# Four-layer graph network: TensorE's eight segment sums of a group placed after all of the next group's products

## The chip, the cores and the metric

The kernel runs on one core of a Trainium2 chip. The metric is the time of one execution on the device in microseconds (us), taken as the median of several runs. One further execution was recorded by the hardware profiler; its instructions, waits and clock are what the profile shows. Its span runs from the first to the last instruction.

## What is computed

There are 100,000 nodes with 16 features each and 50,000 edges sorted by target. Four layers follow each other, each of the form `x = x + layer(relu(layernorm(x)))`:

```python
h = jnp.maximum(_layernorm(x, axis=-1), 0.0)
x = x + _L0_gnn_ref(h, edge_index, edge_weight, ...)     # gathered row times a scalar of the edge
h = jnp.maximum(_layernorm(x, axis=-1), 0.0)
x = x + _L1_gnn_ref(h, edge_index, edge_attr_2, ...)     # 16 products x_j @ w[k], weighted by 16 basis values of the edge
h = jnp.maximum(_layernorm(x, axis=-1), 0.0)
x = x + _L2_gnn_ref(h, edge_index, edge_attr_8, ...)     # two edge-conditioned products, one per direction, plus h @ Wr + bias
h = jnp.maximum(_layernorm(x, axis=-1), 0.0)
x = x + _L3_gnn_ref(h, edge_attr_8, node_vec1, ...)      # tensor product of row and edge, silu; then the same on the nodes
```

In each layer a row of `h` is gathered for every edge, a message is made of it with a small matrix product and the edge's attributes, and the messages are added up per target node (`segment_sum`).

## The kernel before

The edges lie in 448 columns of 128; eight columns make a group, so each layer has 56 groups. A loop goes round a ring of four groups (`RING = 4`, 14 rounds), its first round written out ahead of it. Layers are numbered 0 to 3. The program of every engine is written out by hand; semaphores alone tie the engines together, and each engine does its instructions in the order in which they stand.

For a group g the work in layers 1 and 2 is as follows.

- **GpSimd** gathers eight times 128 rows of `table` into `rows` (L452), up to four groups ahead. SyncE fetches the edge records (L359) after it has stored the finished group four back (L365).
- **ScalarE** makes the weights of the sums, `at_lo`: eight Abs (L730) and one Relu over all of them (L740); in layer 1 also the edge's basis (`hats`, L736 and L743). It may overwrite the buffer (two of them, by turns) once TensorE has done all eight sums of group g-2: that is the wait at L728. Then it copies the transposed rows out of PSUM into `featT` (L762 in layer 1; L759 in layer 2, twice, with gain and shift). In layer 2 it also moves the rows for the root term (L750, L767).
- **TensorE** transposes the rows (L577; in layer 2 also those of the root term, L556), and makes four products of `featT` with constant weights (`product`, L550), 512 columns wide in layer 1 and 288 in layer 2. They are called p0 to p3 below. There are two PSUM buffers for them (`psP`), so p2 must wait until VectorE has consumed p0, and p3 until p1 is consumed (L549). In layer 2 the root products follow (L566). The eight sums (`sums`, L541) are made one group late: those of group g-1 stand in the program of group g, in two halves of four, S0-3 and S4-7, each 224 columns wide. They need `at_lo` and `spread` of group g-1 and room in `psK`, that is, VectorE must have used what group g-2 left there.
- **VectorE** multiplies each product with the edge's values straight out of PSUM (L1128 in layer 1, L1141 in layer 2; called m0 to m3), reduces (L1133; L1149 in layer 2 after the root products), spreads the messages over 14 columns (L1085), and then runs the eight sums of group g-1 one after the other into a running total (`run`, L1103). In layer 2 it then adds the root term to x (L1185, L1187). Then the next group begins.

All matmuls are float32 and appear in the profile as two records each: a "x4" of L550 is two products, a "x8" of L541 is four sums.

Before the change TensorE's order in a group is: transpose, p0, p1, S0-3 of the preceding group, p2, p3, root products (layer 2), S4-7 of the preceding group. Layer 0 has no products at all, and layer 3 has two, p0 and p1, so that nothing stands between the halves there.

Of the kernel before, what the change touches and what calls it, by code (L numbers as in the profile page):

```python
# [72 lines left out]
def build_gnn(nc, x_in, src_in, dst_in, attr2_in, attr8_in, attr8_rev_in, ew_in, w0_in, slw_in, w1_in,  # L73
# [10 lines left out]
    with ctx:  # L84
# [407 lines left out]
        def _(pe):  # L492
# [23 lines left out]
            for l in range(4):  # L516
                e = ed[l]
                if l == 1:
                    pe.wait_ge(expanded, 1)
                if l == 1:  # L520
                    parts = [(0, W1[:, m * 512:(m + 1) * 512]) for m in range(4)]
                elif l == 2:
                    parts = [(s, W2[s][:, q * 288:(q + 1) * 288]) for s in range(2) for q in range(2)]
                elif l == 3:
                    parts = [(0, W3[:, m * 512:(m + 1) * 512]) for m in range(2)]
                else:
                    parts = []
                n = len(parts)

                def sums(i, k, half, first=False):  # L530

                    q = i * RING + (k - 1)
                    par = (k - 1) % 2
                    if half == 0:
                        pe.wait_ge(e["spread"], q + 1)
                        pe.wait_ge(e["lo"], q + 1)
                    if not first:
                        pe.wait_ge(e["run"], q * G + (4 * half + 4 - G))
                    for t in range(4 * half, 4 * half + 4):
                        o = t // 2 * 512 + t % 2 * BW  # L540
                        nc.tensor.matmul(psK[:, o:o + BW], at_lo[par][:, t * P:(t + 1) * P],  # L541
                                         spread[par][:, t * BW:(t + 1) * BW], start=True, stop=True)\
                            .then_inc(e["summed"], 1)

                def product(i, k, m, first):
                    g = i * RING + k
                    s, w = parts[m]
                    if m >= 2 or not first:
                        pe.wait_ge(e["used"], g * n + (m - 1))  # L549
                    nc.tensor.matmul(psP[m % 2][:, 0:w.shape[1]], featT[:, s * P:(s + 1) * P], w,  # L550
                                     start=True, stop=True).then_inc(e["prod"], 1)

                def root_rows(i, k):
                    pe.wait_ge(root_s["rows"], i * RING + (k + 1))
                    for b in range(BLOCKS[k][1]):
                        nc.tensor.transpose(psT[:, 256 + b * P:256 + (b + 1) * P], rootH[:, b * P:(b + 1) * P],  # L556
                                            ident[:, :])

                def root_products(i, k, first):
                    g = i * RING + k  # L560
                    pe.wait_ge(root_s["rowsS"], g + 1)
                    if not first:
                        pe.wait_ge(root_s["added"], g)
                    for b in range(BLOCKS[k][1]):
                        for s in range(2):
                            kk = nc.tensor.matmul(psR[:, b * P:(b + 1) * P],  # L566
                                                  rootT[:, (2 * s + b) * P:(2 * s + b + 1) * P],
                                                  Wroot[s], start=s == 0, stop=s == 1)
                    kk.then_inc(root_s["sums"], 1)

                def group(i, k, first=False, second=False):
                    g = i * RING + k
                    if l:
                        pe.wait_ge(gath[k], i * GATHERED + (PAST_GATHERED[l] + GATHERED))
                        if l == 2:
                            root_rows(i, k)
                        nc.tensor.transpose(psT[:, (k % 2) * P:(k % 2 + 1) * P], rows[k][:, :], ident[:, :])\  # L577
                            .then_inc(e["bandT"], 1)
                        pe.wait_ge(e["bandS"], g + 1)
                        product(i, k, 0, first)  # L580
                        product(i, k, 1, first)
                    if not first:
                        sums(i, k, 0, second)
                    for m in range(2, n):
                        product(i, k, m, first)
                    if l == 2:
                        root_products(i, k, first)
                    if not first:
                        sums(i, k, 1, second)

                for k in range(RING):
                    group(0, k, k == 0, k == 1)
                with pe.Fori(1, ROUNDS) as i:
                    for k in range(RING):
                        group(i, k)
                sums(ROUNDS, 0, 0)
                sums(ROUNDS, 0, 1)
                if l == 1:
                    pe.wait_ge(late_in, LATE)
                    nc.tensor.matmul(psR[:, 0:256], mlinT[0:D, :], upd[0:D, :], start=True, stop=True)\  # L600
                        .then_inc(w4_psum, 1)
                    pe.wait_ge(w4_ready, 1)
# [686 lines left out]
```

## Time and profile before

| | us |
|---|---|
| median of 3 runs | 4611.29 (4608.29 to 4612.12) |
| profiled execution, its own time | 4606.3 |
| span of the profiled execution | 4604.4 |
| TensorE matmul busy | 2142.7 (47%) |
| VectorE busy | 2958.1 (64%) |
| ScalarE busy | 1169.5 (25%) |
| GpSimd busy | 2842.6 (62%) |
| mean granted TensorE clock | 0.714 of full speed |

The shares are averages over stages of very different kinds: sorting of the edges, four edge stages, and a node stage before and after each. The edge stage of layer 1 runs from about 1743 to 2509 us of the span, that of layer 2 from about 2670 to 3390, that of layer 3 from about 3519 to 4137. What bounds one of these stages is read from the chain of work inside it and from its waits, not from the shares.

### The profile page before, as it was taken

The page shows a single profiled execution, that of the slowest core. Times are in us where ns is not written, and L with a number is a line of the kernel's source. Part 1 is how long each engine was busy: PE and PEld are TensorE (multiplying, and loading weights), DVE is VectorE, ACT ScalarE, POOL GpSimd, SP SyncE. Part 2 cuts the span into 40 slices and gives each one's busy share as a digit, 9 for nine tenths or more (in the row PEclk, how much of TensorE's full clock was granted, in tenths as well). Part 3 has the DMA queues.
Part 4 walks back from the last instruction along what each step waited for, and adds up shares of the span by engine and source line. Part 5 has one row for each costly group of instructions (what it writes and reads, how often), then busy time and mean ns, then how long its engine had stood idle before and what let it go on. Part 6 is the DMA issues. An engine that isn't in the chain of part 4 may idle for free.

```text
span 4604.4 us, 36046 instructions
## 1 busy us (share of the span) xinstructions
PE 2142.7 (47%) x6770; PEld 1438.3 (31%) x6770; DVE 2958.1 (64%) x4329; ACT 1169.5 (25%) x2942; POOL 2842.6 (62%) x2799
## 2 busy tenths in 40 slices
PE   1100025455200005666665056666632666658998
PEld 1100014444200003343443045555521444443443
DVE  8890026666460006878777967777766777768998
ACT  1010013333310003333332334444412333320110
POOL 4877777777777776555553055555513766745676
PEclk7555556777655557777777577877766888879999
DMA  5010013333520002222222222222232323241010
GB/s 166 7 46 24 8 37 110 103 111 102 88 92 5 5 5 58 72 81 72 75 78 80 87 66 83 84 85 81 84 103 91 98 92 99 93 94 29 26 32 24
DMA packets 200402, 319.82 MB, mean 69 GB/s; under 512 B 83899, under 2 KB 166699, under 8 KB 199972
## 3 DMA queue, kind: packets, MB, share of 16 engines
q1 hardware_dynamic: 112848, 265.61, 16.2%
q0 software_dynamic: 82368, 21.64, 6.0%
q10 hardware_dynamic: 5140, 32.09, 1.8%
q14 instruction: 34, 0.27, 0.0%
q8 instruction: 12, 0.20, 0.0%
HBM read 66.90 MB, written 252.21 MB: 69 GB/s over the span
## 4 chain that ended last, share of the span: by engine, by line
PE 29%; ACT 12%; issue 8%; POOL 5%; DVE 5%; SPq 2%; DMA 1%; ACTq 0%; POOLq 0%; DVEq 0%
PE psX L550 14%; PE psK L541 13%; ACT work L730 8%; POOL work L485 4%; ACT work L740 2%; ACT hats L736 1%; ACT natD L759 1%; PE psX L566 1%; DVE natS L1239 1%; SPq L395 1%; POOL rows L452 1%; SPq L396 1%; DVE work L1231 0%; DVE work L1103 0%; ACT natD L762 0%
## 5 line engine op out<-in xcount | busy, mean ns | idle before, releaser
L452 POOL DMA_INDIRECT rows<-table,rec x1792 | 1694.2, 945 | 1253.5 <-issue 540.5
L541 PE MATMUL psK<-work 128*128 128x224 f32 x3584 | 961.5, 429 | 646.2 <-DVE work L1085 361.3
L541 PEld LDWEIGHTS psK<-work 128*128 128x128 f32 x3584 | 859.9, 244 | 858.4 <-issue 493.1
L730 ACT ACTIVATE work<-iota,rec 128x128 f32<-128x128 f32 x1792 | 547.6, 388 | 1955.2 <-PE psK L541 1301.7
L550 PE MATMUL psX<-natD 128*128 128x512 f32 (+1 forms) x1120 | 702.2, 769 | 663.3 <-ACT natD L762 439.8
L1103 DVE SCALAR_TENSOR_TENSOR work<-work,keep,psK 128x224 f32<-128x224 f32 x1792 | 799.7, 446 | 238.6 <-DVE work L1103 45.4
L550 PEld LDWEIGHTS psX<-natD 128*128 128x128 f32 x1120 | 287.1, 273 | 875.2 <-issue 820.2
L434 POOL DMA_INDIRECT edges_by_dst<-natD,pos x391 | 440.3, 1126 | 184.8 <-issue 126.7
L434 POOL DMA_INDIRECT edges_by_src<-natS,pos x391 | 407.0, 1041 | 127.3 <-issue 127.3
L1085 DVE TENSOR_TENSOR work<-at_hi,psX 128x1792 f32<-128x1792 f32 x224 | 452.3, 2019 | 6.1 <-ACT psX L772 0.3
L642 PE MATMUL psX<-natD,work 128*128 128x512 f32 x784 | 377.5, 613 | 11.3 <-ACT work L808 1.0
L577 PE MATMUL psX<-ident,rows 128*128 128x128 f32 x168 | 47.8, 284 | 692.8 <-DMA rows<-table,rec 692.7
L485 POOL TENSOR_TENSOR work<-natS 128x512 f32<-128x512 f32 x196 | 248.0, 1275 | 175.7 <-DVE natS L1239 175.7
L1112 DVE TENSOR_TENSOR psX<-rows,rec 128x128 f32<-128x128 f32 x56 | 16.8, 300 | 456.4 <-DMA rows<-table,rec 456.4
L1239 DVE TENSOR_TENSOR natS<-psX,h 128x1024 f32<-128x1024 f32 x196 | 240.8, 1229 | 43.1 <-PE psX L642 43.1
L740 ACT ACTIVATE work<-work,one 128x1024 f32<-128x1024 f32 x224 | 256.3, 1144 | 5.5
L1121 DVE TENSOR_TENSOR natD<-hats 128x128 f32<-128x128 f32 x56 | 16.3, 291 | 370.6 <-ACT hats L743 369.7
L577 PEld LDWEIGHTS psX<-ident,rows 128*128 128x128 f32 x168 | 24.0, 143 | 701.2 <-issue 530.6
L1128 DVE TENSOR_TENSOR natD<-psX,natD 128x512 f32<-128x512 f32 x224 | 149.9, 689 | 105.2 <-PE psX L550 98.2
L642 PEld LDWEIGHTS psX<-natD,work 128*128 128x128 f32 x784 | 135.9, 190 | 239.6 <-DVE natS L1239 131.1
L1231 DVE TENSOR_REDUCE work<-work 128x64 f32<-128x512 f32 x196 | 201.7, 1031 | 0.0
L1141 DVE TENSOR_TENSOR natD<-psX,rec 128x288 f32<-128x288 f32 x224 | 97.1, 453 | 127.8 <-PE psX L550 126.3
(142 smaller groups left out, 1879.4 us busy)
## 6 DMA issues: line engine op xcount, KB each, us to landing
scan<-work SPq DMA_DIRECT2D x224, 896.0 KB, 3.8
rows<-table,rec POOLq DMA_INDIRECT x1792
table<-h ACTq DMA_DIRECT2D x28, 896.0 KB, 3.6
work<-scan SPq DMA_DIRECT2D x168, 112.0 KB, 2.0
rec<-edges_by_dst SPq DMA_DIRECT2D x112, 84.0 KB
natD<-scan SPq DMA_DIRECT2D x56, 112.0 KB, 2.0
edges_by_dst<-natD,pos POOLq DMA_INDIRECT x391, 2.1
edges_by_src<-natS,pos POOLq DMA_INDIRECT x391
```

Of the source, the lines that this page charges most:

```text
L434: pool.indirect_dma_start(out=rec_by[s].ap(), out_offset=bass.IndirectOffsetOnAxis(ap=pos[s][0:n, u:u + 1], axis=0), in_=nat[0:n, u * F:(u ...
L452: pool.indirect_dma_start(out=rows[k][:, u * D:(u + 1) * D], out_offset=None, in_=table.ap(), in_offset=bass.IndirectOffsetOnAxis(ap=rec[k ...
L485: nc.gpsimd.tensor_tensor(hf, w[:, :, 0:8, :], w[:, :, 8:16, :], ALU.add).then_inc(up["half"], 1)
L541: nc.tensor.matmul(psK[:, o:o + BW], at_lo[par][:, t * P:(t + 1) * P], spread[par][:, t * BW:(t + 1) * BW], start=True, stop=True)\
L550: nc.tensor.matmul(psP[m % 2][:, 0:w.shape[1]], featT[:, s * P:(s + 1) * P], w, start=True, stop=True).then_inc(e["prod"], 1)
L642: k = nc.tensor.matmul(psQ[q % 2][:, j * 512:(j + 1) * 512], rt[:, b * P:(b + 1) * P], W4[:, m * 512:(m + 1) * 512], start=True, stop=True)
L730: a = S.activation(at_lo[par][:, t * P:(t + 1) * P], iota1[:, :], ACT.Abs, bias=field(l, k, LO[ORDER[l]])[:, t, :])
L740: S.activation(at_lo[par], at_lo[par], ACT.Relu, scale=-1.0, bias=one[:, :]).then_inc(e["lo"], 1)
L1085: V.tensor_tensor(spread[par].rearrange("p (u c f) -> p u c f", c=BC, f=D), v3(at_hi[par][:, :], BC)[:, :, :, None].to_broadcast([P, G, BC ...
L1103: V.scalar_tensor_tensor(acc[par][:, t * BW:(t + 1) * BW], was, keep[s][:, bass.ds(q * G + t, 1)], psK[:, o:o + BW], ALU.mult, ALU.add).th ...
L1231: k = V.tensor_reduce(v3(tD[:, 64 * q:64 * q + 64]), products(q)[1].rearrange("p u i k -> p u k i"), AX.X, ALU.add)
L1239: V.tensor_tensor(v3(wide[q % DEEP]), v3(psQ[q % 2]), bc(h[:, bass.ds(c * CW + 64 * q, 64)]), ALU.mult).then_inc(up["used"], 1)
```

## The change

In `group` of TensorE's program, the four products of a group (in layer 2 also its root products) are issued one after the other, directly after the transposed rows have been copied; then both halves of the preceding group's sums are issued together. Nothing else is altered: the same instructions, waits, buffers and operands on all engines.

```diff
                         pe.wait_ge(e["bandS"], g + 1)
-                        product(i, k, 0, first)
-                        product(i, k, 1, first)
+                        for m in range(n):
+                            product(i, k, m, first)
+                        if l == 2:
+                            root_products(i, k, first)
                     if not first:
                         sums(i, k, 0, second)
-                    for m in range(2, n):
-                        product(i, k, m, first)
-                    if l == 2:
-                        root_products(i, k, first)
-                    if not first:
                         sums(i, k, 1, second)
```

## Rows read from the trace of the kernel before

**Rows 1.** The page: the chain that ended last, by engine and line.
```profile
PE psX L550 14%; PE psK L541 13%; ACT work L730 8%; POOL work L485 4%; ACT work L740 2%; ACT hats L736 1%; ACT natD L759 1%; PE psX L566 1%; DVE natS L1239 1%; SPq L395 1%; POOL rows L452 1%; SPq L396 1%; DVE work L1231 0%; DVE work L1103 0%; ACT natD L762 0%
```
**Rows 2.** Three edge stages: length, busy PE, PEld, DVE, ACT, POOL, granted clock, DMA.
```profile
1743.00:2509.00 766.00, 499.88 (x1402) 309.44 (x1402) 608.60 (x892) 258.00 (x826) 415.11 (x439) 0.76 0.24 74
...
2670.00:3390.00 720.00, 485.14 (x1882) 406.91 (x1883) 527.38 (x999) 300.07 (x774) 415.04 (x440) 0.79 0.27 80
...
3519.00:4137.00 618.00, 395.05 (x1176) 265.83 (x1176) 461.08 (x727) 224.20 (x608) 414.60 (x439) 0.81 0.33 92
```
**Rows 3.** Waits in layer 1's edge stage: total us, times, longest.
```profile
ACT work L730 <- PE psK L541: 481.5, 54, 9.1
...
POOL rows L452 <- DMA rec<-edges_by_src: 192.6, 51, 4.6
```
**Rows 4.** Waits in layer 2's edge stage.
```profile
ACT work L730 <- PE psK L541: 397.0, 54, 8.1
```
**Rows 5.** The chain inside layer 1, TensorE's part of one group: start, us, what.
```profile
1832.91 3.78 PE psX L550 x4
1836.69 1.80 PE psK L541 x8
1838.49 1.72 PE psX L550 x4
1840.21 1.53 PE psK L541 x8
...
1846.45 0.12 issue
```
**Rows 6.** TensorE in layer 1, slices of 0.8 us: busy, granted clock, DMA.
```profile
2136.20:2137.00 0.80, 0.80 (x3) 0.50 0.08 5
2137.00:2137.80 0.80, 0.80 (x5) 0.68 0.44 154
```
**Rows 7.** Layer 1's timeline, from m3 of one group to m0 of the next.
```profile
2126.98 0.69 DVE L1128 TENSOR_TENSOR natD<-psX,natD 128x512 f32<-128x512 f32 x1 [0.17 <-PE psX L550]
...
2133.37 3.77 PE L550 MATMUL psX<-natD 128*128 128x512 f32 x4 [4.81 <-ACT natD L762]
...
2137.06 1.29 DVE L1128 TENSOR_TENSOR natD<-psX,natD 128x512 f32<-128x512 f32 x2
```
**Rows 8.** The chain inside layer 2, four groups in a row.
```profile
3040.87 1.23 PE psX L550 x4
...
3053.16 2.29 PE psX L550 x4
3055.45 2.99 PE psK L541 x8
...
3066.70 2.28 PE psX L550 x4
...
3079.85 2.28 PE psX L550 x4
3082.13 2.01 PE psK L541 x8
...
3086.00 1.53 PE psK L541 x8
...
3092.07 1.23 PE psX L550 x4
```
**Rows 9.** Layer 2's timeline: p0 with p1, then m0 with m1, of two groups.
```profile
2938.46 1.23 PE L550 MATMUL psX<-natD 128*128 128x288 f32 x4 [4.22 <-ACT natD L759]
...
2941.30 0.81 DVE L1141 TENSOR_TENSOR natD<-psX,rec 128x288 f32<-128x288 f32 x2
...
2950.76 2.28 PE L550 MATMUL psX<-natD 128*128 128x288 f32 x4 [4.16 <-ACT natD L759]
...
2953.65 0.82 DVE L1141 TENSOR_TENSOR natD<-psX,rec 128x288 f32<-128x288 f32 x2
```
**Rows 10.** The page's groups: spreading the messages on VectorE (line, engine, count | busy, mean ns).
```profile
L1085 DVE TENSOR_TENSOR work<-at_hi,psX 128x1792 f32<-128x1792 f32 x224 | 452.3, 2019 | 6.1 <-ACT psX L772 0.3
```

## The prediction

> **What bounds the kernel now.** I read the chain that ended last first: products (L550, with 14%) and sums (L541, with 13%) are its two largest pieces, and ScalarE's Abs (L730, 8%) comes next [rows 1]. The reader is to see that these are the lines of the edge stages, and that VectorE, which has the larger busy share, hardly stands in the chain. Next come the stages one by one. The edge stages of layers 1 and 2 are 766 and 720 us long; TensorE is busy for 500 and 485 of them and VectorE for 609 and 527 [rows 2]; neither fills its stage, so the bound is a loop through several engines. The waits give its missing link: ScalarE stands for 481.5 us in layer 1 and 397.0 us in layer 2 before the first Abs of a group, released by TensorE's sums, 54 times each [rows 3, 4]. So the loop of a group is: last sum of group g-2, eight Abs and the Relu, copy of the transposed rows, p0 of group g, the rest of TensorE's burst, last sum of group g-1, and on to the next Abs.
>
> The chain inside layer 1 shows that burst without a gap: p0 and p1 3.78 us, S0-3 1.80, p2 and p3 1.72, S4-7 1.53, after which 1846.45 + 0.12 = 1846.57 is the next p0, 13.66 us after the last one [rows 5]. The first 3.78 us are at 1.2 GHz: the slice that ends at 2137.0 has a granted clock of 0.50, the next one 0.68 [rows 6], and p0 began at 2133.37 [rows 7]. So the rise to 2.4 GHz comes some 4 us into an unbroken burst. Layer 2 is a loop of the same kind with one more feature. Four starts of p0 in a row lie 12.29, 13.54, 13.15 and 12.22 us apart, 51.20 us in all, and then the pattern repeats (3040.87 and 3092.07 have the same 1.23 us) [rows 8]. In the first of these four p0 and p1 take 1.23 us, in the three others 2.28 or 2.29; S0-3 takes 2.99 us in one and 2.01 in another [rows 8]. So two cycles are short because of the clock: in one the burst starts at 2.4 GHz, in the other the rise comes early.
>
> **The change, part by part.** *Where it acts.* Layer 0 has no products, and layer 3 has only p0 and p1, after which both halves already stand together. Layers 1 and 2, 112 of 224 groups, are reordered. No instruction and no transfer is added or removed.
>
> *The sums move behind the products.* The loop ends with the last sum, before and after. A burst has the same 8.8 us of work in layer 1, so the order inside it costs nothing in itself as long as TensorE doesn't wait inside it. What the change takes away is a cover: between p1 and p2 lay S0-3, in which VectorE did m0, and likewise m1 before p3. p2 now stands directly behind p1 and has to wait for m0. What is queued behind that wait is p3, the root products, all eight sums, and the next transpose; who waits for them is ScalarE's next Abs. So each us of waiting there is a us on the loop.
>
> *When m0 comes.* VectorE's work from m3 of one group to m0 of the next has no wait on TensorE that matters: 2126.98 to 2137.06, 10.08 us [rows 7]. After the change p3 (and so m3) is done earlier against the last sum, which starts the next cycle, by the length of S0-3, 1.53 us where it runs at 2.4 GHz as S4-7 does now [rows 5]. In layer 1 m0 begins 3.69 us after p0 now [rows 7]; it will begin 3.69 - 1.53 = 2.16 us after p0 and end 0.69 later, at 2.85, while p1 ends at 3.77 [rows 7]. The cover is still there, with 0.9 us to spare; without it the loss would be what m0 lasts beyond p1. p3 is closer: m1 can begin only when p1 is complete, lasts 0.69, and p2 lasts 0.86 (half of 1.72 [rows 5]) at 2.4 GHz; with 0.12 us from a released wait to the start [rows 5] the gap is between 0 and some 0.15 us per group, 0 to 8 us over 56 groups. I take 2 us, close to the lower end: the two product pairs in question run partly at 1.2 GHz, which makes p2 longer than m1.
>
> In layer 2, by the same working, m0 begins 2953.65 - 2950.76 = 2.89 us after p0 in a group that starts at 1.2 GHz, so 1.36 after the change, and ends 0.41 later (half of 0.82) at 1.77; p1 ends at 2.28 [rows 9]. No wait there. In a group that starts at 2.4 GHz m0 would begin 2941.30 - 2938.46 - 1.53 = 1.31 and end 1.72 us after p0, but p1 ends at 1.23 [rows 9]. There TensorE stands: 0.49 us, 0.12 for the release [rows 5], and the loading of the weights; the trace shows no such restart inside a burst, the nearest being the release of p0. I put it at 0.6 to 0.9 us. One group in four starts so, 14 in all: 8 to 13 us.
>
> *What the delay does to the clock.* A direct loss of 8 to 13 us is not the end of it, since the two short cycles are short because of where their start falls. A start that falls later can lose the fast stretch: then 12.29 or 12.22 becomes like its neighbours, 13.54 and 13.15, whose mean is 13.34. That is 1.05 or 1.12 us for each. One short cycle in four lost costs 14 x 1.1 = 15 us, both cost 30. It can also go the other way: later starts in cold groups have the clock rise earlier in their burst and win time back, to nothing lost at all. So layer 2 lies between 0 and +30. I take +22, one short cycle lost wholly and the other by half: it is the fast start itself that the pause of up to 0.9 us spoils, by most of its 1.05 us, and its follower is moved by it.
>
> *Other queues.* ScalarE's Abs wait for the eighth sum, which stays last. SyncE stores a group after VectorE's last `run`, which keeps its place in VectorE's queue. GpSimd is busy 415 of 766 and of 720 us [rows 2] and waits 192.6 us in layer 1 for edge records [rows 3]; it gathers groups ahead, so its slack takes up a us. VectorE's `run` needs the sums S0-3 after m3 (0.69 us [rows 7]), a reduce and the spread (2.02 us [rows 10]), 2.7 us or more after p3; TensorE has them 1.53 us after p3 [rows 5], and S4-7 another 1.53 us later, while VectorE does the first four steps of `run`. So no new wait arises there. VectorE gets p2 earlier than now, but it isn't late in this loop, so that gives nothing.
>
> *Sum.* +2 (layer 1) +22 (layer 2) = +24 us. Against the profiled execution: 4606.3 + 24 = 4630.3. The median of the runs is 5.0 us above the profiled execution (4611.3), so I forecast 4635.
>
> **A rule of the Trainium skill against the change.** Rows 8 and 9 show a burst's start at either level of the clock, and a new pause inside a burst only in the groups that start fast. The Trainium skill, "TensorE: Matmul & The Clock Gate", section "A second HAM failure mode: psum-queue depth-cycling", says that a kernel whose matmul groups are parted by small pauses for PSUM buffers pays again and again for the clock's fall and rise. By that rule layer 2 would stand nearer to its upper end; no row of before shows a pause inside a burst, so it is not shown here.
>
> **The rivals.**
> *No change.* The clock takes the delay back. For it: layer 1's cycle is 13.66 us [rows 5], and layer 2's four cycles come back after 51.20 us with the same split [rows 8], as if start and clock hold each other; a shorter slow stretch in the next cold burst then repays a late start. Against it: the fast start is lost all the same. Time: 0 to +8 us, 4611 to 4619.
> *A larger loss.* m0 becomes late in every group of layer 2 and the clock never gets a fast or early start: all cycles like the longest, 13.54 in place of 12.80, 56 x 0.74 = +41 us, and with up to 8 in layer 1 +49: 4652 to 4660. For it: the cover of 0.5 us in the cold groups (2.28 - 1.77) is thin. The rule of the Trainium skill above would make this of it.
> *Faster.* The starts of layer 2 come to lie so that a third one of four is short: 14 x (13.34 - 12.25) = 15 us less, 4596. It decides from the point at which the later start of one group still falls into the fast stretch that its predecessor left. For it: products done in one go may hold the clock up for longer. Against it: TensorE's work in a burst is the same and its idle time between bursts, over 4 us, is unchanged [rows 9].
> That the change doesn't act is excluded by the order of the queue.
>
> **How the numbers follow.** Forecast (+9 to +35 us) 0.52; no change 0.30; larger loss 0.10; faster 0.08. A measurement of this kernel can tell some 0.2%, 9.2 us, from no change. Faster by more than that 0.08, within 0.30, slower 0.62. The range goes from the no-change case to the middle of the larger loss: 4608 to 4656.
>
> **What would show it.** In the profile after: p0 to p3 in one piece and a row of sixteen L541 records behind them in layers 1 and 2; layer 1's cycle still near 13.7 us; in layer 2 a new wait of L550 for m0 (L1141) of 0.5 to 0.9 us where p0 and p1 run at 2.4 GHz; fewer bursts that start fast, and a mean cycle of 13.0 to 13.4 in place of 12.80; ScalarE's wait before Abs longer by the same sum; layers 0 and 3 as before. I am wrong if layer 1's cycle moves, if p2 waits in groups that start at 1.2 GHz, or if layer 2's starts keep their 51.20 us.

## The result, and the profile after

The median after is 4618.3 us (4611.4 to 4626.1), the median before, measured beside it, 4609.6 us (4603.8 to 4614.7): a ratio of 1.0019, with an interval of 1.0013 to 1.0026. That is 8.7 us slower, 6 to 12 by the interval, and just under the 9.2 us that were set as the least change to be told from none. The forecast was +24 us: the direction is right and the time lies in the range, but the size is nearly three times too large. That the range holds the time is owed to its lower end, which was taken from the rival "no change"; the forecast's own bounds, +9 to +35, just miss it.

The profiled execution after takes 4619.0 us, its span 4617.1. In the code after, the lines below the edit have numbers three lower: the multiplies m0 to m3 are L1125 (layer 1) and L1138 (layer 2), Abs is L727, the copy of the transposed rows L759 (layer 1) and L756 (layer 2), `run` L1100. Products (L550), root products (L566) and sums (L541) keep theirs.

The chain that ended last, on the page after, answers to [rows 1]:

```profile
PE psX L550 15%; PE psK L541 11%; ACT work L727 7%; POOL work L485 4%; ACT work L737 2%; PE psX L566 1%; POOL rows L452 1%; ACT hats L733 1%; ACT natD L756 1%; DVE natS L1236 1%; SPq L395 1%; SPq L396 1%; DVE work L1100 1%; DVE work L1228 0%; ACT natD L759 0%
```

The products have gained a percent of the chain and the sums have lost two: the products now stand first in the burst, so they take more of its part at 1.2 GHz (in layer 1 p0 to p3 take 5.76 us of a burst in place of 3.78 + 1.72 = 5.50, as its chain below and [rows 5] show). The edge stages of layers 1 to 3 (columns as in [rows 2]):

```profile
1744.00:2510.00 766.00, 500.41 (x1402) 299.43 (x1402) 613.68 (x892) 258.03 (x826) 414.90 (x439) 0.75 0.25 74
2672.00:3402.00 730.00, 493.93 (x1885) 398.18 (x1884) 535.66 (x1001) 300.04 (x774) 415.34 (x439) 0.77 0.27 79
3530.00:4150.00 620.00, 395.56 (x1176) 265.48 (x1176) 461.38 (x727) 224.22 (x608) 414.58 (x440) 0.81 0.33 92
```

Only layer 2 has grown noticeably, and its granted clock has gone from 0.79 to 0.77. Measured between the first and the last transpose of its 56 groups (L577), layer 1 went from 740.5 to 741.8 us, layer 2 from 699.4 to 711.7, and layer 3, which the change doesn't touch, from 597.2 to 598.7 (over all kernels here that leave layer 3 as it was it lies between 593.3 and 600.4). So the loss in the profiled execution is 12.3 us in layer 2 and little besides.

The waits of layer 1, which answer to [rows 3] (total us, times, longest), and below the "..." those of layer 2, which answer to [rows 4]:

```profile
ACT work L727 <- PE psK L541: 483.2, 54, 9.0
...
POOL rows L452 <- DMA rec<-edges_by_src: 193.0, 51, 4.9
...
ACT work L727 <- PE psK L541: 409.9, 54, 8.9
...
PEld psX L550 <- DVE natD L1138: 48.1, 107, 1.1
...
PE psX L550 <- DVE natD L1138: 2.9, 5, 0.6
```

ScalarE waits 1.7 us longer before Abs in layer 1 and 12.9 us longer in layer 2, the same 12 us as the stage. The last line is new: the matmuls of p2 and p3 stand for VectorE's multiplies, but only five times in the 56 groups, 2.9 us in all; of the 48.1 us for which their weight loads stand (the line above it) the rest holds up no matmul. The five are the bursts that still start at 2.4 GHz. One of them in the timeline of layer 2 (start, length, engine and line, idle time before it and what ended that):

```profile
3046.74 1.23 PE L550 MATMUL psX<-natD 128*128 128x288 f32 x4 [4.22 <-ACT natD L756]
...
3048.05 0.81 DVE L1138 TENSOR_TENSOR natD<-psX,rec 128x288 f32<-128x288 f32 x2
...
3048.55 2.29 PE L550 MATMUL psX<-natD 128*128 128x288 f32 x4 [0.59 <-DVE natD L1138]
```

p0 and p1 take the 1.23 us of [rows 9], m0 begins 3048.05 - 3046.74 = 1.31 us after p0, then TensorE stands for 0.59 us until m0 is done, and p2 and p3 follow at 1.2 GHz (2.29 us). The chain of layer 2 around this burst, to be held against [rows 8] (start, length, what):

```profile
3048.06 0.45 DVE natD L1138
3048.51 0.04 issue
3048.55 2.29 PE psX L550 x4
3050.84 1.71 PE psX L566 x8
3052.55 4.16 PE psK L541 x16
...
3061.18 3.89 PE psX L550 x8
3065.07 0.89 PE psX L566 x8
3065.97 3.04 PE psK L541 x16
...
3073.49 4.22 PE psX L550 x8
...
3086.14 4.20 PE psX L550 x8
```

m0 stands in the chain in the first burst only; in the three behind it p0 to p3 are one piece. This burst starts at 3046.74 and the next at 3061.18, a cycle of 14.44 us; the two behind it are 12.31 and 12.65 long. In the chain the same burst comes back at a distance of twelve groups:

```profile
2734.63 2.29 PE psX L550 x4
...
2891.55 2.29 PE psX L550 x4
```

From 2734.63 to 2891.55 are 156.9 us, from there to 3048.55 again 157.0. So four groups of 51.20 us [rows 8] have become twelve groups of 157.0, where three times 51.20 would be 153.6: 13.08 us a group in place of 12.80. One burst in twelve runs p0 and p1 at 2.4 GHz now, one in four before; the burst behind it has only its first pass at 2.4 GHz (3.89 us for p0 to p3, against 4.22 in the next).

Layer 1's chain, which answers to [rows 5]:

```profile
1835.36 5.76 PE psX L550 x8
1841.12 3.04 PE psK L541 x16
...
1849.00 5.76 PE psX L550 x8
1854.77 3.04 PE psK L541 x16
```

Products and sums are two pieces without a gap, 8.80 us together, and the next burst starts 13.64 us later, as before.

### The profile page after: what moved, and what is told of

The parts are those of the page before. It is cut to its first block, busy times and chain, and to the rows that moved or that the text cites. A ratio compares the mean times of both kernels' runs of the same rounds, so it can differ in the third digit from the quotient of the medians.

```text
span 4617.1 us, 36046 instructions
## 1 busy us (share of the span) xinstructions
PE 2156.9 (47%) x6770; PEld 1422.7 (31%) x6770; DVE 2970.9 (64%) x4329; ACT 1169.5 (25%) x2942; POOL 2840.6 (62%) x2799
## 4 chain that ended last, share of the span: by engine, by line
PE 29%; ACT 12%; issue 9%; POOL 5%; DVE 5%; SPq 2%; DMA 1%; ACTq 0%; POOLq 0%; DVEq 0%
PE psX L550 15%; PE psK L541 11%; ACT work L727 7%; POOL work L485 4%; ACT work L737 2%; PE psX L566 1%; POOL rows L452 1%; ACT hats L733 1%; ACT natD L756 1%; DVE natS L1236 1%; SPq L395 1%; SPq L396 1%; DVE work L1100 1%; DVE work L1228 0%; ACT natD L759 0%
## 5 line engine op out<-in xcount | busy, mean ns | idle before, releaser
L541 PE MATMUL psK<-work 128*128 128x224 f32 x3584 | 874.2, 406 | 639.4 <-DVE work L1082 358.9
L550 PE MATMUL psX<-natD 128*128 128x512 f32 (+1 forms) x1120 | 739.7, 827 | 677.3 <-ACT natD L759 447.3
L727 ACT ACTIVATE work<-iota,rec 128x128 f32<-128x128 f32 x1792 | 547.6, 388 | 1966.5 <-PE psK L541 1316.0
L541 PEld LDWEIGHTS psK<-work 128*128 128x128 f32 x3584 | 800.3, 228 | 772.2 <-issue 460.4
L1100 DVE SCALAR_TENSOR_TENSOR work<-work,keep,psK 128x224 f32<-128x224 f32 x1792 | 799.8, 446 | 236.6 <-DVE work L1100 45.4
L550 PEld LDWEIGHTS psX<-natD 128*128 128x128 f32 x1120 | 302.6, 296 | 991.0 <-issue 816.8
L577 PE MATMUL psX<-ident,rows 128*128 128x128 f32 x168 | 47.6, 283 | 687.9 <-DMA rows<-table,rec 687.8
L577 PEld LDWEIGHTS psX<-ident,rows 128*128 128x128 f32 x168 | 23.9, 142 | 696.0 <-issue 531.0
L1125 DVE TENSOR_TENSOR natD<-psX,natD 128x512 f32<-128x512 f32 x224 | 155.0, 692 | 100.1 <-PE psX L550 93.4
L1138 DVE TENSOR_TENSOR natD<-psX,rec 128x288 f32<-128x288 f32 x224 | 102.0, 457 | 108.4 <-PE psX L550 106.8
```

The lines of the kernel that those rows point to most:

```text
L727: a = S.activation(at_lo[par][:, t * P:(t + 1) * P], iota1[:, :], ACT.Abs, bias=field(l, k, LO[ORDER[l]])[:, t, :])
L1100: V.scalar_tensor_tensor(acc[par][:, t * BW:(t + 1) * BW], was, keep[s][:, bass.ds(q * G + t, 1)], psK[:, o:o + BW], ALU.mult, ALU.add).th ...
```

## The experiments

The theory: all of the loss is layer 2's, it comes from the wait of p2 for m0 in bursts that start fast, and what that wait costs is settled by the clock. The rivals: a loss in layer 1 or in the queue order as such; a plain sum of delays, without a clock that answers.

**One layer at a time.** `l1_only` has the new order in layer 1 alone, `l2_only` in layer 2 alone; the other layer keeps the old one.

```diff
-                        for m in range(n):
+                        for m in range(n if l in (1,) else 2):      # l2_only: (2,)
...
+                    if l not in (1,):
+                        for m in range(2, n):
+                            product(i, k, m, first)
```

> The new order in layer 1 alone; layer 2 keeps the order of before. Theory (the loss is a wait for m0 in layer 2's bursts that start at 2.4 GHz): 0 to +3 us against before, layer 1's cycle still 13.65 us. Rival (the small wait of p3 for m1 in layer 1 adds up): +4 to +8 us, cycle 13.72 to 13.8.

> The new order in layer 2 alone; layer 1 keeps the order of before. Theory: the whole of the measured loss, +6 to +12 us, layer 2's mean cycle about 13.0 in place of 12.7 to 12.8, with bursts that start fast in one of twelve groups in place of one of four. Rival (the loss is layer 1's): 0 to +4 us.

Measured: `l1_only` 4606.4 against 4608.7 us, ratio 0.9996 (0.9987 to 1.0005); `l2_only` 4619.5, ratio 1.0025 (1.0014 to 1.0035). In `l2_only` layer 2 lasts 713.4 us between its first and last transpose, with the same pause and long cycle every twelve groups. The order costs nothing in layer 1; the whole loss is layer 2's.

**A cover put back.** `root_cover` is the kernel after, with layer 2's root products, which don't wait for m0, between p1 and p2. The sums stay behind all products.

```diff
                         for m in range(n):
+                            if l == 2 and m == 2:
+                                root_products(i, k, first)
                             product(i, k, m, first)
-                        if l == 2:
-                            root_products(i, k, first)
```

> The changed kernel, with layer 2's root products moved between p1 and p2; the sums stay together at the end, in both layers. Root products need nothing of m0 and last 0.5 to 0.9 us at 2.4 GHz. Theory (p2's wait of 0.75 us for m0 in the fast bursts is the cause): the wait is filled, layer 2's cycle goes back to 12.80 and fast starts to one in four; time within 4 us of before. Rival (it is the sums being made in one piece, or VectorE getting p2 and p3 at another time): the loss stays, +6 to +12 us.

Measured: 4602.0 against 4608.7 us, ratio 0.9988 (0.9979 to 0.9997). Four burst starts in its chain:

```profile
2845.04 2.28 PE psX L550 x4
2847.32 1.71 PE psX L566 x8
2849.03 1.85 PE psX L550 x4
...
2858.39 2.28 PE psX L550 x4
...
2871.47 2.28 PE psX L550 x4
...
2885.13 2.05 PE psX L566 x8
```

The starts are 13.35 and 13.08 us apart, the burst whose root products start at 2885.13 is again one with 2.4 GHz in p0 and p1, and four cycles make 51.2 us as in the kernel before. That burst in the timeline:

```profile
2883.64 1.23 PE L550 MATMUL psX<-natD 128*128 128x288 f32 x4 [4.22 <-ACT natD L756]
...
2885.13 2.05 PE L566 MATMUL psX<-natD 128*128 128x128 f32 x8 [0.26 <-DVE x L1182]
...
2885.54 0.81 DVE L1138 TENSOR_TENSOR natD<-psX,rec 128x288 f32<-128x288 f32 x2
...
2886.97 1.76 PE L550 MATMUL psX<-natD 128*128 128x288 f32 x4
```

m0 ends later here than in the kernel after, some 2.35 us after p0 in place of 1.77, and yet p2 doesn't wait for it: the root products fill the time (0.89 us at 2.4 GHz, 1.71 at 1.2). They aren't free of VectorE altogether; in the fast burst shown they stand 0.26 us for its addition of the last root term to x (L1182). With the cover the fast starts and the time came back. The sums' place isn't the cause; the missing cover is. The kernel is 5.5 us faster than before by the ratio, a little outside the 4 us that were expected; in the profiled executions 2.0 us lie in the first five groups of layer 2, and for the rest no run shows a cause. Moving the root products also takes away VectorE's waits for them ahead of its reduce (42.6 us in layer 2 of the kernel after, none listed here). This run alone doesn't part that from the cover; the next pair does, since it puts off m0 and leaves the root products where they are.

**More work ahead of m0.** Two more VectorE comparisons, 0.27 us each, whose results nobody reads, stand ahead of m0 in layer 2: in the kernel before (`dose_before`) and after (`dose_after`).

```diff
                         columns(i, k)
+                        for r in range(2):
+                            V.tensor_tensor(v3(spare[:, r * G * BC:(r + 1) * G * BC], BC), ..., ALU.is_equal)
                         for m in range(4):
```

> The kernel before, with two more VectorE instructions of 0.27 us each (copies of the one at L1080, into unused tiles) ahead of m0 in layer 2, so that m0 comes 0.54 us later. Theory: the sums S0-3 between p1 and p2 cover it. In a burst that starts at 1.2 GHz m0 would end 2.89 + 0.54 + 0.41 = 3.84 us after p0, in one that starts at 2.4 GHz 3.79, and S0-3 ends there at 5.3 and 4.1 us. Layer 2's cycle stays at 12.80 us, the time within 4 us of before. Rival (VectorE's own work is part of layer 2's bound, so that each of 56 groups pays 0.54 us): +30 us.

> The changed kernel with the same two VectorE instructions ahead of m0 in layer 2. Theory: without the sums as cover m0 is late in every burst: in those that start at 1.2 GHz it ends 1.77 + 0.54 = 2.31 us after p0, and p2, free at 2.08, waits to about 2.6. Layer 2's cycle rises by 0.6 us or more over 12.80, +30 to +50 us against before, at least twice the change's own loss. Rival (only fast bursts wait, and the clock takes the rest back): +10 to +20 us.

Measured: `dose_before` 4611.2 against 4608.6 us, ratio 1.0004 (0.9994 to 1.0014), layer 2's mean cycle 12.80 as before; `dose_after` 4633.6, ratio 1.0054 (1.0037 to 1.0071), mean cycle 13.36 (mean cycles here and below: between the transposes of a layer's thirteenth and fifty-fourth group). The records of the two comparisons last 0.27 us each, but m0 comes only 0.37 us later, as a burst of `dose_after` shows (L1142 is m0 there):

```profile
3055.06 0.46 DVE L1136 TENSOR_TENSOR spare<-iota,rec 128x112 f32<-128x112 f32 x2
3055.43 0.82 DVE L1142 TENSOR_TENSOR natD<-psX,rec 128x288 f32<-128x288 f32 x2
```

With S0-3 as cover this delay cost nothing; without it it cost some 16 us on top of the change's own loss. Products that start at 1.2 GHz now wait as well: p2 starts up to 2.38 us after p0 instead of 2.08. The mechanism holds. The size, +25 us (17 to 33 by the interval), lies between the theory's +30 to +50, which had counted 0.54 us for the delay, and the rival's +10 to +20.

**A delay ahead of the burst.** ScalarE gets one (`act_delay`) or two (`act2_before`, `act2_after`) small copies of 0.24 us ahead of the copy that p0 waits for, in layer 1, where each lies on the loop. The 0.24 us are the length of a copy's record; in the chain one copy takes 0.15 us (`act_delay`) and two take 0.29 (`act2_before`):

```profile
2009.41 0.15 ACT spare L765
```

```profile
2012.64 0.29 ACT spare L765 x2
```

Summed plainly, that is 56 x 0.15 = 8 us or 56 x 0.29 = 16 us, less than the 13 to 27 us that the rivals below had taken from the record's length.

```diff
+                        if l == 1:
+                            for r in range(1):                      # act2: range(2)
+                                S.activation(spare[:, r * 64:(r + 1) * 64], iota1[:, 0:64], ACT.Copy)
                         a = S.activation(featT[:, 0:P], ps, ACT.Copy)
```

> The kernel before, with one more ScalarE instruction (a copy of 128x64 into an unused tile, some 0.25 to 0.3 us) ahead of the copy of the transposed rows in layer 1, which is on the loop. Theory (in layer 1 the clock's rise and the start of the burst hold each other, so that a later start is paid back by a shorter stretch at 1.2 GHz): layer 1's cycle stays at 13.65 us and the time within 4 us of before. Rival (the loop is a plain sum of its pieces): +0.25 to +0.3 us in each of 56 groups, +14 to +17 us.

> The kernel before with two such extra ScalarE instructions (measured at 0.24 us each) ahead of the copy of the transposed rows in layer 1. Theory (start and clock rise hold each other): still paid back, layer 1's cycle 13.65 us, time within 5 us of before. Rival (the first 0.24 us was the end of what is paid back, or the loop is a plain sum): +0.24 to +0.48 us per group, +13 to +27 us.

> The changed kernel with the same two instructions in layer 1. Theory: the later a burst starts, the earlier in it comes the rise to 2.4 GHz, so p1 and p2 get shorter and p2 and p3 run into their waits for m0 and m1, which the sums no longer cover: layer 1's cycle goes above 13.65 us, to 14.0 to 14.5, and the time to +25 to +55 us against before. So the change has used up slack in layer 1 that its own time doesn't show. Rival (layer 1's order has no part in it): layer 1 stays at 13.65 us and the time at the change's own +5 to +13 us.

Measured: `act_delay` 4607.3 against 4608.7 us, ratio 1.0000 (0.9991 to 1.0009); `act2_before` 4606.0 against 4606.8, ratio 0.9999 (0.9990 to 1.0009); `act2_after` 4615.0, ratio 1.0021 (1.0011 to 1.0030), which is the change's own loss. Layer 1's edge stage in these three, in this order (columns as in [rows 2]):

```profile
1743.00:2509.00 766.00, 490.85 (x1400) 303.69 (x1398) 609.12 (x893) 263.82 (x874) 412.58 (x437) 0.78 0.24 74
```

```profile
1743.00:2509.00 766.00, 484.84 (x1394) 297.83 (x1395) 606.40 (x887) 273.67 (x935) 414.86 (x438) 0.82 0.24 73
```

```profile
1743.00:2509.00 766.00, 482.38 (x1385) 284.92 (x1385) 609.68 (x882) 274.34 (x938) 418.50 (x441) 0.86 0.24 73
```

ScalarE is busy 6 and 16 us longer than in [rows 2], yet the cycle stays at 13.65 to 13.68 us, because TensorE is busy 9, 15 and 17 us less at a clock of 0.78, 0.82 and 0.86 in place of 0.76. 8 and 16 us would be ratios of 1.0018 and 1.0035, outside both intervals. A later start is paid for by a shorter part at 1.2 GHz. For `act2_after` I had expected that the cover lost in layer 1 would show; it doesn't. p3 does start late there, but only slightly (the two passes of p2 start 3.40 and 3.83 us after p0, the first of p3 4.35, some 0.1 us late), and the clock pays for that too. The rival was right.

**A clock that can't answer.** Four 512-wide products of constants into the product buffer, which is free then, fill TensorE's idle time behind the row transpose in layers 1 and 2, in the old order (`warm_before`) and in the new one (`warm_after`). Their results are overwritten.

```diff
+                        if l in (1, 2):
+                            if not first:
+                                pe.wait_ge(e["used"], g * n - 1)
+                            for _ in range(4):
+                                nc.tensor.matmul(psP[0], ident[:, :], W1[:, 0:512], start=True, stop=True)
                         pe.wait_ge(e["bandS"], g + 1)
```

> The kernel before, with four more matmuls of constants, 512 columns wide, into the free product buffer after the transposed rows of every group of layers 1 and 2; they run while ScalarE prepares the next burst, 3.4 of its 4.5 to 5.0 us at 2.4 GHz, and their results are overwritten by p0. Theory: with TensorE busy in the pause every burst starts at 2.4 GHz; then VectorE's loop is the bound (from m3 to the next m0 10.08 us in layer 1, and m0, p2, p3 behind each other 2.9 us): cycles of about 13.0 us in layer 1 and 11.6 in layer 2, -80 to -120 us. Rival (the extra matmuls only delay p0): slower by up to 100 us.

> The changed kernel with the same four matmuls. Theory: p2 now waits for m0 in every group, as all bursts start fast, but VectorE's loop is the bound in both orders, so it is as fast as the kernel before with the same matmuls: cycles 13.0 and 11.6 us, -80 to -120 us, within 15 us of that kernel. Rival (each wait of p2 for m0 lengthens the loop of TensorE and ScalarE, as it did in the fast bursts of layer 2): 0.75 to 1.1 us in each of 112 groups more than the other, 84 to 120 us slower than that kernel.

Measured: 4501.8 us (ratio 0.9768, 0.9752 to 0.9784) and 4497.2 us (0.9755, 0.9739 to 0.9772). Layers 1 and 2 of `warm_before`:

```profile
1743.00:2446.00 703.00, 584.85 (x1802) 324.63 (x1801) 590.57 (x862) 253.85 (x813) 412.50 (x437) 1.00 0.28 78
2632.00:3262.00 630.00, 554.44 (x2280) 376.44 (x2278) 515.03 (x974) 296.93 (x767) 412.78 (x437) 1.00 0.33 90
```

The clock is 1.00 in both stages and their mean cycles are 12.94 and 11.51 us; `warm_after` has 12.93 and 11.52. The order costs nothing any more, and the 84 to 120 us of the rival don't come. p2 waits for m0 in nearly every group, but in both orders, as the timelines in layer 1 show, `warm_before` first:

```profile
2100.39 1.68 PE L541 MATMUL psK<-work 128*128 128x224 f32 x8
2103.30 1.99 PE L550 MATMUL psX<-natD 128*128 128x512 f32 x4 [1.24 <-DVE natD L1133]
```

```profile
2104.61 1.98 PE L550 MATMUL psX<-natD 128*128 128x512 f32 x4 [1.23 <-ACT natD L764]
2107.83 1.98 PE L550 MATMUL psX<-natD 128*128 128x512 f32 x4 [1.24 <-DVE natD L1130]
```

In layer 1 these waits are 53.4 us in 52 groups of `warm_before` and 56.9 us in 54 of `warm_after`. S0-3 end 1.24 us before m0 lets p2 start, so with TensorE at 2.4 GHz throughout they are no full cover either: the chain of both kernels runs through VectorE's own work and, once in a group, from m0 through p2 and p3 (2.00 us) back to VectorE. So the pair shows that the sums' place is indifferent there. It doesn't price the pause, which both kernels have; what the pause cost in the kernel after, it cost where TensorE's burst closes the loop.

**Both together.** `best_root` keeps TensorE warm in layers 1 to 3, has the root products between p1 and p2, and gives layer 1 a third product buffer, `psR`; the reduced messages go to SBUF for that. `best_after` is the same with the root products behind p3.

```diff
+                    if l == 1:
+                        if m == 3 or not first:
+                            pe.wait_ge(e["used"], g * n + (0, -2, -1, 1)[m])
+                        to = (psP[0], psP[1], psR, psP[0])[m]
...
+                        if l in (1, 2, 3):
...
+                            if l == 2 and m == 2:                  # best_root alone
+                                root_products(i, k, first)
```

> A version that puts the findings together: the four extra matmuls per group in layers 1 to 3, the root products of layer 2 between p1 and p2, and in layer 1 a third product buffer (the bank that held the reduced messages, which go to SBUF there), so that p2 waits for nothing of its own group. Theory: layer 1's loop loses the wait of m2 for p2, 13.0 to about 12.1 us; layer 2's reduce no longer waits for root products after p3, 11.5 to about 11.0; layer 3, whose bursts start at both levels now, gains 0 to 0.6 us per group: -170 to -215 us against before. Rival (GpSimd's gathers, 10 us a group, or the edge records become the bound): no cycle under 11.5, -110 to -140 us.

> The same without the move of the root products: layer 2 in the changed order. Theory: layer 1 and 3 as in the other, layer 2's cycle 11.5 us: 20 to 35 us slower than the other. Rival (root products' place doesn't matter once bursts start fast): within 5 us of the other.

Measured: `best_root` 4407.1 against 4606.8 us, ratio 0.9566 (0.9550 to 0.9582); `best_after` 4415.5, ratio 0.9587 (0.9571 to 0.9603). Both beat the two kernels of this case by some 190 to 210 us. The mean cycles of layers 1 to 3 in `best_root` are 12.12, 11.31 and 10.13 us. Layer 1's 12.12 in place of the 12.94 of `warm_before` went with p2's own buffer, which speaks against a pause that is free even at 2.4 GHz (the reduced messages moved to SBUF too; no run parts the two). The 8 us between `best_root` and `best_after` lie between what theory and rival gave, so both missed. In layer 2 of `best_after` p2 waits for m0 and VectorE's reduce waits for the late root products; in `best_root` the first of these waits is 2.9 us in 12 groups and the second doesn't occur. Which of them makes the 8 us isn't shown. The two in `best_after`:

```profile
PE psX L557 <- DVE natD L1150: 35.8, 48, 0.9
...
DVE psX L1158 <- PE psX L573: 18.5, 42, 0.5
```

## Why the prediction was right in direction and wrong in size

**Right: where it acts and what bounds it.** Layer 1 lost nothing (`l1_only`; 2 us had been allowed), layer 3 moved by the 1.5 us that lie within the scatter, and ScalarE's wait before Abs grew by as much as the stage. GpSimd, the edge records and VectorE's `run` did not become late: GpSimd's wait for records is 193.0 us against 192.6 [rows 3].

**Right: when m0 comes.** In layer 1 and in the bursts of layer 2 that start at 1.2 GHz p2 doesn't wait; in those that start fast it does. m0 was put at 1.31 us after p0 in such a burst, and that is where it began in the one shown. The pause was put at 0.6 to 0.9 us. Measured: 0.59 us of idle time, and a first pass of 0.64 instead of 0.48 us (as p0's is in a burst that starts at 1.2 GHz): 0.75 together. From the end of m0 to p2 it was 0.04 us, where I had used the 0.12 of a release by ScalarE. `root_cover` and the two dose runs show that this wait is the cause. The mean cycle of 13.08 us lies in the 13.0 to 13.4 that were named as a sign. The pause itself came in five groups, not in the fourteen of the sum, because most fast starts were gone.

**Wrong: "What the delay does to the clock", the +22 of the sum.** The profile has 12.3 us in its place, the medians 8.7 for the whole kernel. The step was "one short cycle lost wholly and the other by half", and both halves of it are off.

The fast start fares worse than I took. Two of three such bursts no longer start fast, and the third is not like its neighbours but longer: 14.44 us. The granted clock in slices of 0.8 us shows why (busy, granted clock, DMA), first the kernel before, from p0 at 3040.87, then after, from p0 at 3046.74:

```profile
3041.60:3042.40 0.80, 0.80 (x5) 0.78 0.06 6
...
3044.80:3045.60 0.80, 0.80 (x3) 0.59 0.94 302
```

```profile
3047.40:3048.20 0.80, 0.57 (x3) 0.79 0.01 1
...
3054.60:3055.40 0.80, 0.80 (x6) 0.94 0.08 10
```

Between the lines shown the clock is 0.50. At two levels, 0.50 and 1.00, a slice at 0.78 was fast for 0.56 of its length, so the clock fell at 3042.05 before and rose at 3045.46; after, it fell at 3047.86 and rose at 3054.70. In both kernels it fell 1.1 to 1.2 us after p0, behind more than 4 us of idle time and still inside p1, which ends at 3047.97. So the pause, which comes behind p1, didn't bring the fall; what came later with it is the rise. TensorE worked 3.41 us at 1.2 GHz before and 6.84 - 0.59 = 6.25 after. Half of the difference is lost, 1.42 us; with the pause of 0.75 that is 2.17, close to the 14.44 - 12.29 = 2.15 by which the cycle grew.

The other cycles fare better than I took. Before, the three cycles out of four that start at 1.2 GHz have a mean of (13.54 + 13.15 + 12.22) / 3 = 12.97 us [rows 8]. After, the eleven others out of twelve have (157.0 - 14.44) / 11 = 12.96. I had let the other short cycle, 12.22, lose half of its gain and compared the lost fast start with 13.34, the mean of the two long cycles. Instead the eleven hold three cycles of 12.2 to 12.3 us and two of 12.7 and 12.9, and their mean is that of the three before: a lost fast start costs 12.97 - 12.29 = 0.68 us, not 1.05, and the other short cycle nothing. To call the 12.22 the follower of the fast start was a misreading besides: in [rows 8] it starts at 3079.85 and ends with the next fast start at 3092.07, so it comes ahead of a fast start and not behind one. In twelve groups this makes 2 x 0.68 + 2.15 = 3.5 us, against the 3.4 counted from the starts (157.0 - 153.6); the step had 3 x (1.05 + 0.56) = 4.8. Over 56 groups the new pattern would cost 16 us; the stage has 12.3, since the pattern sets in only with the sixth group; the five ahead of it took 59.5 us in place of 61.8.

**Why the other groups kept their mean.** The rival "No change" had a reason: start and rise hold each other, and a late start is repaid by a shorter part at 1.2 GHz. `act_delay` and `act2_before` show it by itself for layer 1, with 8 and 16 us that vanish; for layer 2, where no run delays the start alone, it is argued and not shown. I had the rows for it, layer 1's constant 13.66 us among them, and used it as a rival only, not inside the sum. That layer 2's fast starts are not held in the same way, so that the change ended at +8.7, just above that rival's 0 to +8, and not at nothing, the forecast saw rightly. By which rule the pattern settles at twelve groups stays open; no run here varied that by itself.

The rule of the Trainium skill weighed in the prediction ("TensorE: Matmul & The Clock Gate", "A second HAM failure mode: psum-queue depth-cycling") would have layer 2 near its upper end of +30. The trace agrees with its direction, as the burst with the pause had 3.4 us more at 1.2 GHz, though here the clock had fallen ahead of the pause. The size that the prediction gave the rule isn't borne out: one burst in twelve paid those 3.4 us, and the stage lost 12.3.

**The other rivals.** The larger loss (+41 to +49) needed m0 late in every group; even `dose_after` reached only +25. The faster case didn't come; `root_cover` at 0.9988 has fast starts in one group of four, as before.

## What to carry to other kernels

Where a loop's period holds a burst of one engine and a gap, ask first whether the burst runs partly at 1.2 and partly at 2.4 GHz: then a small delay ahead of the burst can cost nothing, and a pause inside it more than its own length, so a sum that holds the clock fixed can miss to either side. What stands between a producer and its consumer in a queue may be a cover: before it is moved, look for other work that doesn't wait for that producer (here the root products) to stand in its place. A record's length is not what an instruction adds to a chain: price an added one by how much later the next one starts. And where half of a burst runs at 1.2 GHz, filling the gap is worth more than ordering the burst: -107 us here, against +9.

## What the runs showed of the hardware that was not expected

- Added work of 0.15 and of 0.29 us per group on the loop of layer 1 left its cycle at 13.65 to 13.68 us; the granted clock rose from 0.76 to 0.78 and 0.82.
- One pause of 0.59 us in a burst that began at 2.4 GHz went with 6.84 us at 0.50 in place of 3.41; with the root products in its place (`root_cover`) it was 3.4 again. In all three kernels the clock fell 1.1 to 1.2 us into such a burst, while p1 was still running.
- A ScalarE copy whose record lasts 0.24 us took 0.15 us of the chain, and two VectorE comparisons of 0.27 us each put the next instruction off by 0.37 us.
- Four constant products per group in the idle time brought the granted clock of two stages from 0.76 and 0.79 to 1.00 and the kernel to 0.977 of its time. With a third buffer, layer 3 filled as well and the root products between p1 and p2 it came to 0.957.
